# A two-layer graph network on one core: the bias sum moved from GpSimd into the projections, one place for raw scores, four stage slots

## The chip, the core and the metric

The kernel runs on one core of one Trainium2 chip. The core's engines work at the same time, each through its own list of instructions, and wait for each other by semaphores: TensorE (PE in the profile; PEld is its weight load), VectorE (DVE), ScalarE (ACT), GpSimd (POOL) and SyncE (SP), which here issues every DMA, in the order in which its list has them. The metric is the device time of one execution in microseconds (us); smaller is better.

## The reference

Two layers over x (4096 nodes by 512) and a 0/1 matrix adj (4096 by 4096), all in float32:

```python
h = jnp.maximum(_layernorm(x, axis=-1), 0.0)
# layer 0
node_att = softmax(h @ node_w, axis=0)
g = h @ edge_w
e = jnp.where(adj > 0, g @ g.T, NEG_BIG)
edge_att = softmax(e, axis=1)
x = x + (adj * (node_att * edge_att)) @ (h @ weight) + bias
# layer 1
h = jnp.maximum(_layernorm(x, axis=-1), 0.0)
x = x + relu((adj @ h) @ weight1)
```

The place of the bias is what the change is about: x + bias is a sum of two inputs, needed once per row of nodes, when the attention's product is added to it.

## The kernel before

Nodes are cut into 32 tiles of 128. Float32 products are made of float16 pairs: a high part (ScalarE writes it, scaled) and a low part, the rest (VectorE writes it), and `product` sums three products of halves over four slices of the inner dimension, so one `product` is 12 matmuls of 128 by 512.

**Projections.** Eight groups of four tiles (`GT` = 4). `project(g, ...)` is written out on PE, ACT and DVE. Its first half has four steps m: PE transposes a quarter of the normalised group g + 1 (`hT`), then makes a quarter of g (`gT`); ACT and DVE write high and low parts of both. Its second half makes four tiles of the support matrix (`s_hi`, `s_lo`). Between the halves DVE takes the row statistics of group g + 2 (`gather_stats`, 4 instructions), in the second half it normalises that group. Group 0 differs: there the transposes of group 1 stand in the second half, each between two support tiles. x arrives in two buffers `xg`, a megabyte for each group; SP loads group g + 2 once group g is normalised (L340 to L344). The results of `project(0)` in the second half are coupled: PE's transposes (1, 2) need DVE's low part (1, 0), and the first product of `project(1)` needs low part (1, 3).

**Rows.** Then 32 steps, one for each tile i of 128 nodes. With R = i // 4, PE makes the score chunks R to 7 of 512 columns (`make_scores`); scores are symmetric, so chunks beyond R are also transposed and kept in DRAM for the later rows (ACT copies the raw chunk to `raw`, PE transposes it, ACT copies it to `scoresT_sb`, SP stores it), and chunks below R are loaded. DVE adds the penalty and takes the maximum (`mask_scores`), ACT takes the exponential, DVE multiplies by adj, ACT and DVE write high and low part of each chunk into a stage slot (`p_hi_of`, `p_lo_of`), and SP transposes the slot by DMA into `pT` (`transpose_probs`). PE multiplies row i's probabilities with the supports in step i + 1 (`add_products`, 96 matmuls), and in the same step transposes the normalised result of row i - 1 (`transpose_h1`) and makes its y (`make_y`).

A step of R = 0 has eight score chunks on PE, a step of R = 7 has one. `SLOTS` says which stage slots a step may use: two up to row 19, three in rows 20 to 23, four in rows 24 to 27 and six in rows 28 to 31, where the places for raw and moved scores are free. ACT's `p_hi_of` waits for the DMA that emptied its slot.

**The bias.** SP loads x of tile i into the one buffer `x_sb` (`next_x`, after chunk 4 of step i + 1), GpSimd adds the bias (`add_bias`, L514), and DVE's `make_x1` (L934), the first thing in step i + 2, adds the attention to it. The same ACT list also casts adj to bfloat16 (`cast_adj`, L577), SP stores it, and DVE makes the penalties from it.

**Layer 1** is the second stretch of matmuls (L1192), with little on the other engines.

## Time and profile before

| | |
|---|---|
| median of 3 runs | 1861.09 us (1858.03 to 1862.14) |
| the profiled execution | 1860.47 us, span 1858.7 us |
| TensorE busy | 1816.0 us, 98% of the span |
| VectorE, ScalarE, GpSimd busy | 981.0, 657.5 and 67.6 us |
| mean DMA traffic | 174 GB/s |

The kernel is limited by one engine over nearly its whole length, so the 42.7 us in which TensorE is not busy are what a change of this kind can win, and any new idle time of TensorE is what it can lose. Busy time of the other engines says little by itself. "Idle before" beside an instruction is how long its engine did nothing before it, with what ended that.

### The profile page before, as it was taken

To read this page: it belongs to the slowest core of one execution; us is meant where nothing else is said; L and a number is where in the kernel's file an instruction comes from. 1 tells how busy PE (TensorE), PEld (TensorE's weight loads), DVE (VectorE), ACT (ScalarE), POOL (GpSimd) and SP (SyncE) were. 2 spreads that over 40 slices of the span, in tenths; PEclk is the share of its full clock that TensorE was granted. 3 is DMA by queue.
4 is the path that set the end of the run, shared out by engine and by line. 5 is a ranking of instruction groups with operands and counts; after the bars stand their busy time and mean duration, and the time that the engine had idled before them with its cause. 6 is when DMAs were issued, how large, how long until landed. Compare 5 with 4: busy or idle time off the path is not lost.

```text
span 1858.7 us, 23633 instructions
## 1 busy us (share of the span) xinstructions
PE 1816.0 (98%) x8710; PEld 867.5 (47%) x8710; DVE 981.0 (53%) x2067; ACT 657.5 (35%) x1062; POOL 67.6 (4%) x80
## 2 busy tenths in 40 slices
PE   6999979999999999999999999999899999999999
PEld 3444534444444444444444444444444444444444
DVE  7766465565556556667676887766761212200000
ACT  3322454444444445544554545554530000000000
POOL 0000000000000000000000000000000000000000
PEclk9999989999999999999999999999999999999999
DMA  5102176666677777887889999999989966744300
GB/s 180 48 32 74 63 178 172 158 181 179 171 175 183 197 182 180 192 215 191 222 206 222 233 233 260 253 253 255 251 196 241 268 188 169 201 107 115 105 17 23
DMA packets 531896, 323.85 MB, mean 174 GB/s; under 512 B 411216, under 2 KB 468560, under 8 KB 521552
## 3 DMA queue, kind: packets, MB, share of 16 engines
q1 hardware_dynamic: 531792, 322.51, 67.8%
q8 instruction: 60, 0.98, 0.2%
q14 instruction: 44, 0.36, 0.1%
HBM read 142.08 MB, written 79.69 MB: 119 GB/s over the span
## 4 chain that ended last, share of the span: by engine, by line
PE 84%; DVE 5%; DMA 4%; ACT 3%; issue 3%; SPq 0%; POOL 0%; DVEq 0%; ACTq 0%; POOLq 0%
PE banks L1060 29%; PE banks L1146 27%; PE banks L1192 24%; PE banks L1066 4%; DMA arena<-shared 2%; ACT probs L583 1%; DVE shared L722 1%; DMA x_sb<-in_x 1%; ACT shared L613 1%; DVE probs L873 1%; DVE probs L881 1%; DVE shared L855 0%; DVE stats L742 0%; ACT shared L577 0%; DMA scores_scratch<-scoresT_sb 0%
## 5 line engine op out<-in xcount | busy, mean ns | idle before, releaser
L1146 PE MATMUL banks<-s_hi,arena 128*128 128x512 f16 x2048 | 630.0, 380 | 0.0
L1146 PE MATMUL banks<-s_lo,arena 128*128 128x512 f16 x1024 | 388.7, 380 | 0.0
L1146 PEld LDWEIGHTS banks<-s_hi,arena 128*128 128x128 f16 x2048 | 200.6, 98 | 232.9 <-issue 1.5
L613 ACT ACTIVATE shared<-probs 128x512 f16<-128x512 f32 x237 | 147.2, 625 | 249.9 <-DMA arena<-shared 225.0
L722 DVE SCALAR_TENSOR_TENSOR shared<-probs,shared 128x512 f16<-128x512 f32 x237 | 165.8, 703 | 119.5 <-ACT shared L613 119.4
L1060 PE MATMUL banks<-gT_hi 128*128 128x512 f16 x576 | 219.1, 380 | 0.0
L1060 PE MATMUL banks<-gT_lo,gT_hi 128*128 128x512 f16 x576 | 219.1, 380 | 0.0
L1060 PE MATMUL banks<-gT_hi,gT_lo 128*128 128x512 f16 x576 | 219.1, 380 | 0.0
L1027 DVE TENSOR_TENSOR s_lo<-s_lo,probs 128x512 f32<-128x512 f32 x32 | 22.1, 692 | 366.1 <-ACT s_lo L691 366.1
L873 DVE CUSTOM_DVE_ANT_0 probs<-banks,shared 128x512 f32<-128x512 f32 x144 | 98.9, 691 | 195.0 <-PE banks L1060 192.6
L1192 PE MATMUL banks<-gT_hi,arena 128*128 128x512 f16 x512 | 194.0, 379 | 0.0
L1192 PE MATMUL banks<-gT_lo,arena 128*128 128x512 f16 x512 | 194.0, 379 | 0.0
L1192 PE MATMUL banks<-gT_hi,s_hi 128*128 128x512 f16 x512 | 194.0, 379 | 0.0
L1192 PE MATMUL banks<-gT_lo,s_hi 128*128 128x512 f16 x512 | 194.0, 379 | 0.0
L881 DVE TENSOR_TENSOR probs<-probs,arena 128x512 f32<-128x512 f32 x256 | 173.5, 685 | 7.6 <-ACT probs L583 7.4
L691 ACT ACTIVATE s_lo<-banks 128x512 f32<-128x512 f32 x32 | 19.1, 597 | 406.5 <-PE banks L1192 406.5
L577 ACT ACTIVATE shared<-arena 128x1024 bf16<-128x1024 f32 x128 | 134.0, 1048 | 70.9 <-DMA adj_scratch<-shared 70.4
L590 ACT ACTIVATE shared<-banks 128x512 f32<-128x512 f32 x112 | 66.8, 597 | 245.3 <-DVE chunk_max L873 244.5
L1146 PEld LDWEIGHTS banks<-s_lo,arena 128*128 128x128 f16 x1024 | 100.3, 98 | 112.7 <-issue 0.8
L583 ACT ACTIVATE probs<-probs,neg_max 128x512 f32<-128x512 f32 (+2 forms) x128 | 145.6, 1141 | 15.5 <-DVE neg_max L962 15.5
L862 DVE TENSOR_REDUCE odd_half<-arena 128x1 f32<-128x2048 uint16 x48 | 109.3, 2278 | 0.0
L873 DVE CUSTOM_DVE_ANT_0 probs<-probs,shared 128x512 f32<-128x512 f32 x112 | 76.8, 690 | 25.9 <-DMA probs<-scores_scratch 19.6
(95 smaller groups left out, 1648.8 us busy)
## 6 DMA issues: line engine op xcount, KB each, us to landing
arena<-in_adj SPq DMA_DIRECT2D x64, 1024.0 KB, 6.1
adj_scratch<-shared SPq DMA_DIRECT2D x128, 256.0 KB, 5.5
scores_scratch<-scoresT_sb SPq DMA_DIRECT2D x112, 256.0 KB, 2.3
probs<-scores_scratch SPq DMA_DIRECT2D x112, 256.0 KB, 3.7
s_lo<-in_adj SPq DMA_DIRECT2D x16, 1024.0 KB, 5.6
arena<-in_x SPq DMA_DIRECT2D x8, 1024.0 KB, 5.3
x_sb<-in_x SPq DMA_DIRECT2D x32, 256.0 KB, 3.9
x_scratch<-x_sb SPq DMA_DIRECT2D x32, 256.0 KB, 5.8
```

The source lines that it names most:

```text
L577: nc.scalar.activation(adj_16[:, q % 2], ring[n % RING][:, q % 2 * QW:(q % 2 + 1) * QW], ACT.Copy).then_inc(adj_16_made, 1)
L583: nc.scalar.activation(piece, piece, ACT.Exp, bias=neg_max[:, :], scale=1.0 / E_SCALE, accum_out=chunk_sum[:, i % 2, g:g + 1]).then_inc(ex ...
L590: nc.scalar.activation(raw[:, raw_slot(m), :], score_ps[computed(i, c) % SCORE_BANKS], ACT.Copy).then_inc(raw_made, 1)
L613: nc.scalar.activation(stage[slot][:, 0], probs[:, c * CW:(c + 1) * CW], ACT.Copy, scale=P_SCALE).then_inc(pT_hi_made, 1)
L722: nc.vector.scalar_tensor_tensor(out=to, in0=src, scalar=scale, in1=hi, op0=ALU.mult, op1=ALU.subtract).then_inc(made, 1)
L862: nc.vector.tensor_reduce(out=odd_half[:, n:n + 1], in_=ring[n % RING].bitcast(mybir.dt.uint16)[:, 0:2 * HALF:2], axis=AX.X, op=ALU.max).t ...
L873: nc.vector.tensor_tensor_reduce(piece, piece if c < R else score_ps[computed(i, c) % SCORE_BANKS], penalty[:, c // 2 % 2, c % 2 * CW:(c % ...
L881: nc.vector.tensor_tensor(piece, piece, ring[n % RING][:, c % 4 * CW:(c % 4 + 1) * CW], ALU.mult).then_inc(probs_made, 1)
L1060: last = nc.tensor.matmul(bank, stationary(a, k), moving(b, k), start=(k == 0 and n == 0), stop=(k == KD - 1 and n == 2))
L1066: last = nc.tensor.transpose(bank[:, b * P:(b + 1) * P], block_of(b), ident[:, :])
L1146: last = nc.tensor.matmul(att_ps[i % 2], pT[:, c, h, b, :], s[:, j, :], start=(j == 0 and m == 0), stop=(j == TILES - 1 and m == 2))
L1192: last = nc.tensor.matmul(banks[:, slot * GT + t, :], adjT_grp[slot][t][:, j * P:(j + 1) * P], y[:, place(j), :], start=(j == 0 and m == 0 ...
```

## The change

- `add_bias` leaves GpSimd. DVE adds the bias to x while x is in `xg`, one instruction for each tile (32 in all), and writes to `xb`, a buffer of one group in `shared`. In `project(0)` the four of group 0 stand in the first half and the four of group 1 in the second; from then on `project(g)` adds group g + 1, one in each step m.
- SP stores each group's `xb` to DRAM (`xb_scratch`) before it loads group g + 2. A new group may be written to `xb` when the store of the last has landed (`xb_out`). The loop over groups in SP's list is written out.
- In the rows `x_sb` is loaded from `xb_scratch`, and `make_x1` waits for that DMA and no longer for GpSimd. The bias itself is kept in `x_sb` during the projections.
- `raw` has one place where it had two: `raw_of` waits for the transposes of the raw chunk before it.
- The freed memory and a new buffer `more_stage` are stage slots: four in rows 0 to 23, five in rows 24 to 27, seven in rows 28 to 31.

```diff
-SLOTS = [[STAGE, STAGE + 1]] * 5 + [[STAGE, STAGE + 1, RAW + 1], [STAGE, STAGE + 1, RAW + 1, MOVED + 1],
-         [STAGE, STAGE + 1, RAW + 1, MOVED + 1, RAW, MOVED]]
+RAW, MOVED = 4, 5
+SLOTS = [[0, 1, 2, 3]] * 6 + [[0, 1, 2, 3, MOVED + 1], [0, 1, 2, 3, MOVED + 1, RAW, MOVED]]
...
+        bias_sb = x_sb
+
+        xb = shared[:, 4096:8192].bitcast(f32).rearrange("p (t d) -> p t d", t=GT)
...
-            with sp.Fori(0, (GROUPS - 2) // 2) as s:
-                for half_ in range(2):
-                    g = s * 2 + half_
+            def store_xb(g):
+                sp.wait_ge(xb_made, g * GT + GT)
+                sp.dma_start(xb_dram[g * GT:(g + 1) * GT].rearrange("t p d -> p t d"), xb).then_inc(xb_out, 16)
+
+            for g in range(GROUPS):
+                if g + 2 < GROUPS:
                     sp.wait_ge(h_made, g * GT + GT)
-                    sp.dma_start(xg[:, half_], x_groups[bass.ds(g + 2, 1)].rearrange("o p t d -> (o p) t d")
-                                 ).then_inc(xg_in[half_], 16)
+                store_xb(g)
+                if g + 2 < GROUPS:
+                    sp.dma_start(xg[:, g % 2], x_groups[g + 2]).then_inc(xg_in[g % 2], 16)
...
-            def add_bias(i):
-                pool.wait_ge(x_in, i * 16 + 16)
-                nc.gpsimd.tensor_tensor(x_sb[:, :], x_sb[:, :], bias_sb[:, :], ALU.add).then_inc(xb_made, 1)
...
-                wait_from(act, scoresT_done, raw_before(m))
-                nc.scalar.activation(raw[:, raw_slot(m), :], score_ps[computed(i, c) % SCORE_BANKS], ACT.Copy).then_inc(raw_made, 1)
+                if m == 0:
+                    act.wait_ge(xb_out, GROUPS * 16)
+                wait_from(act, scoresT_done, m)
+                nc.scalar.activation(raw, score_ps[computed(i, c) % SCORE_BANKS], ACT.Copy).then_inc(raw_made, 1)
...
+            def add_bias(g, slot, t):
+                if isinstance(g, int) and g == 0:
+                    dve.wait_ge(bias_in, 16)
+                else:
+                    dve.wait_ge(xb_out, g * 16)
+                nc.vector.tensor_tensor(xb[:, t], xg[:, slot, t], bias_sb[:, :], ALU.add).then_inc(xb_made, 1)
...
+                    if first:
+                        add_bias(0, 0, m)
+                    elif ahead is not None:
+                        add_bias(g + 1, 1 - slot, m)
...
+                    if first:
+                        add_bias(1, 1, t)
...
-                dve.wait_ge(xb_made, i + 1)
+                dve.wait_ge(x_in, i * 16 + 16)
```

SP's list at the start of the projections. Before: the loads of group g + 2 stand in a loop, right behind the first loads, and wait for the normalised group alone (`arena` holds xg).

```order
L336 DMA s_hi<-in_L1_gnn_weight 128x4x512
L338 DMA bias_sb<-in_L0_gnn_bias 128x512
L340 UNCONDITIONAL_BRANCH
L340 ISA
L344 ISA [waits h_made]
L344 DMA arena<-in_x 128x4x512
```

After:

```order
L330 DMA s_hi<-in_L1_gnn_weight 128x4x512
L332 DMA x_sb<-in_L0_gnn_bias 128x512
L336 DMA xb_scratch<-shared 128x4x512 [waits xb_made,h_made]
L343 DMA arena<-in_x 128x4x512
L336 DMA xb_scratch<-shared 128x4x512 [waits xb_made,h_made]
L343 DMA arena<-in_x 128x4x512
```

Each load of x now stands behind a store that waits for DVE's sums.

DVE's list in the middle of `project(0)`, before: the last low parts of group 0, the statistics of group 2, and the second half begins.

```order
L722 SCALAR_TENSOR_TENSOR gT_lo<-banks,gT_hi 128x512 [waits g_hi_made]
L742 BN_STATS stats<-arena 128x6 [waits hT_done,xg_in0]
L742 BN_STATS stats<-arena 128x6 x3
L769 SCALAR_TENSOR_TENSOR probs<-banks,probs 128x512 [waits hT_hi_made]
L722 SCALAR_TENSOR_TENSOR s_lo<-banks,s_hi 128x512 [waits s_hi_made,stats_made]
L747 BN_AGGR moments<-stats 128x2 x4
```

After:

```order
L775 TENSOR_TENSOR shared<-arena,x_sb 128x512 [waits bias_in]
L714 SCALAR_TENSOR_TENSOR gT_lo<-banks,gT_hi 128x512 [waits g_hi_made]
L775 TENSOR_TENSOR shared<-arena,x_sb 128x512 [waits bias_in]
L734 BN_STATS stats<-arena 128x6 [waits hT_done,xg_in0]
L734 BN_STATS stats<-arena 128x6 x3
L761 SCALAR_TENSOR_TENSOR probs<-banks,probs 128x512 [waits hT_hi_made]
L714 SCALAR_TENSOR_TENSOR s_lo<-banks,s_hi 128x512 [waits s_hi_made,stats_made]
L775 TENSOR_TENSOR shared<-arena,x_sb 128x512 [waits xb_out]
```

The sums of x and bias stand ahead of the statistics that wait for the load (`xg_in0`), and between the low parts of the second half.

ACT's list where step 0 passes to step 1, before: high parts of the probabilities (L613) with the DMA that each waits for, raw copies (L590), copies of transposed scores (L596) and casts of adj (L577).

```order
L613 ACTIVATE shared<-probs 128x512 [waits pT_in3,probs_made]
L613 ACTIVATE shared<-probs 128x512 [waits pT_in4,probs_made]
L577 ACTIVATE shared<-arena 128x1024 [waits adj_16_out0,penalty_made,ring_in0]
L613 ACTIVATE shared<-probs 128x512 [waits pT_in5,probs_made]
L577 ACTIVATE shared<-arena 128x1024 [waits adj_16_out1,penalty_made,ring_in0]
L590 ACTIVATE shared<-banks 128x512 [waits scoresT_done,masked]
L596 ACTIVATE scoresT_sb<-banks 128x512 [waits scoresT_out1,scoresT_done]
```

After:

```order
L605 ACTIVATE shared<-probs 128x512 [waits pT_in1,probs_made]
L605 ACTIVATE shared<-probs 128x512 [waits pT_in2,probs_made]
L567 ACTIVATE shared<-arena 128x1024 [waits adj_16_out0,penalty_made,ring_in0]
L605 ACTIVATE more_stage<-probs 128x512 [waits pT_in3,probs_made]
L567 ACTIVATE shared<-arena 128x1024 [waits adj_16_out1,penalty_made,ring_in0]
L582 ACTIVATE shared<-banks 128x512 [waits scoresT_done,masked]
L588 ACTIVATE scoresT_sb<-banks 128x512 [waits scoresT_out1,scoresT_done]
```

The order of the instructions is the same; each high part waits for a DMA two chunks older.

## Rows read from the trace of the kernel before

**Rows 1.** The page, part 1: busy time by engine
```profile
PE 1816.0 (98%) x8710; PEld 867.5 (47%) x8710; DVE 981.0 (53%) x2067; ACT 657.5 (35%) x1062; POOL 67.6 (4%) x80
```

**Rows 2.** Windows: PE, PEld, DVE, ACT, POOL busy; granted clock, DMA share, GB/s
```profile
230.00:300.00 70.00, 58.69 (x280) 28.62 (x278) 39.67 (x77) 35.11 (x56) 0.00 (x0) 0.93 0.75 192
300.00:560.00 260.00, 260.00 (x1288) 128.92 (x1286) 152.20 (x316) 122.95 (x202) 10.96 (x12) 1.00 0.65 167
960.00:1140.00 180.00, 178.63 (x862) 85.26 (x861) 139.87 (x296) 94.47 (x151) 9.88 (x11) 1.00 0.92 225
1140.00:1240.00 100.00, 100.00 (x479) 47.15 (x478) 71.80 (x176) 49.18 (x77) 5.67 (x7) 1.00 1.05 262
1240.00:1340.00 100.00, 94.91 (x446) 43.38 (x444) 70.83 (x174) 48.37 (x77) 6.46 (x7) 1.00 1.01 260
1340.00:1430.00 90.00, 86.32 (x400) 39.50 (x398) 41.05 (x100) 23.43 (x38) 5.99 (x7) 0.98 0.88 198
```

**Rows 3.** Timeline of project(0), by start: us, us taken, engine, line
```profile
13.34 53.78 SPq L344 DMA_DIRECT2D arena<-in_x  x4
...
35.09 2.46 DVE L742 BATCH_NORM_STATS2 stats<-arena 128x6 f32<-128x512 f32 x4
...
38.28 0.63 PE L1066 MATMUL banks<-ident,arena 128*128 128x128 f32 x4
...
44.17 0.69 DVE L769 SCALAR_TENSOR_TENSOR probs<-banks,probs 128x512 f16<-128x512 f32 x1
...
44.98 2.76 PE L1060 MATMUL banks<-probs,shared 128*128 128x512 f16 x12
```

**Rows 4.** DMA issues: engine, count, KB each, median us from issue to landing
```profile
arena<-in_x SPq DMA_DIRECT2D x8, 1024.0 KB, 5.3
x_scratch<-x_sb SPq DMA_DIRECT2D x32, 256.0 KB, 5.8
...
out<-s_lo SPq DMA_DIRECT2D x32, 256.0 KB, 2.7
```

**Rows 5.** Groups by line: busy us, mean ns of one, idle before and its releaser
```profile
L514 POOL TENSOR_TENSOR x_sb<-x_sb,bias_sb 128x512 f32<-128x512 f32 x32 | 41.0, 1281 | 508.9 <-DMA x_sb<-in_x 508.9
...
L1027 DVE TENSOR_TENSOR s_lo<-s_lo,probs 128x512 f32<-128x512 f32 x32 | 22.1, 692 | 366.1 <-ACT s_lo L691 366.1
```

**Rows 6.** Timeline of project(1), between its halves
```profile
58.92 2.47 DVE L742 BATCH_NORM_STATS2 stats<-arena 128x6 f32<-128x512 f32 x4
...
62.30 5.35 PE L1060 MATMUL banks<-arena,probs 128*128 128x512 f16 x24 [0.29 <-DVE s_lo L722]
```

**Rows 7.** Timeline where step 0 passes to step 1, ACT, SP and PE
```profile
246.55 0.63 ACT L613 ACTIVATE shared<-probs 128x512 f16<-128x512 f32 x1 [3.53 <-DMA arena<-shared]
...
249.84 0.54 SPq L392 DMA_DIRECT2D adj_scratch<-shared  x1
...
252.66 1.06 ACT L577 ACTIVATE shared<-arena 128x1024 bf16<-128x1024 f32 x1 [0.90 <-DMA adj_scratch<-shared]
...
254.92 1.09 PE L1066 MATMUL banks<-ident,shared 128*128 128x128 f32 x4 [7.44 <-ACT scoresT_sb L596]
```

**Rows 8.** Timelines of rows 28 to 31: transposes of h1 on PE, and their suppliers
```profile
1254.24 0.55 DVE L907 TENSOR_SCALAR h_sb<-x_sb,moments,rstd 128x512 f32<-128x512 f32 x1
...
1257.34 0.27 PE L1066 MATMUL banks<-ident,h_sb 128*128 128x128 f32 x1
...
1284.97 0.66 PE L1066 MATMUL banks<-ident,h_sb 128*128 128x128 f32 x4 [1.13 <-DVE h_sb L907]
...
1301.51 0.75 DVE L934 SCALAR_TENSOR_TENSOR x_sb<-banks,row_fac,x_sb 128x512 f32<-128x512 f32 x1 [2.77 <-POOL x_sb L514]
...
1331.38 1.06 ACT L577 ACTIVATE shared<-arena 128x1024 bf16<-128x1024 f32 x1 [4.31 <-DMA adj_scratch<-shared]
...
1374.30 0.66 PE L1066 MATMUL banks<-ident,h_sb 128*128 128x128 f32 x4 [1.73 <-DVE h_sb L907]
...
1398.11 0.60 PE L1066 MATMUL banks<-ident,h_sb 128*128 128x128 f32 x4
```

More of the change, by code:

```diff
@@ L40 @@
 SCORE_BANKS = 3
-STAGE, RAW, MOVED = 0, 2, 4
-SLOTS = [[STAGE, STAGE + 1]] * 5 + [[STAGE, STAGE + 1, RAW + 1], [STAGE, STAGE + 1, RAW + 1, MOVED + 1],
-         [STAGE, STAGE + 1, RAW + 1, MOVED + 1, RAW, MOVED]]
+RAW, MOVED = 4, 5
+SLOTS = [[0, 1, 2, 3]] * 6 + [[0, 1, 2, 3, MOVED + 1], [0, 1, 2, 3, MOVED + 1, RAW, MOVED]]
 MASKED_EARLY = 4
@@ L75, in is_moved @@
     return c > i // SUPER
-def raw_slot(m):
-    return m % 2 if RAW + 1 not in SLOTS[moved_at(m) // SUPER] else 0
 def moved_slot(m):
@@ L88, in moved_at @@
     return next(i for i in range(TILES) if moved(i + 1, (i + 1) // SUPER + 1) > m)
-def raw_before(m):
-    return max([k + 1 for k in range(m) if raw_slot(k) == raw_slot(m)], default=0)
 def moved_before(m):
@@ L135, in build_program @@
     scores_dram = nc.dram_tensor("scores_scratch", (TILES, P, N), f32, kind="Internal").ap()
+    xb_dram = nc.dram_tensor("xb_scratch", (TILES, P, D), f32, kind="Internal").ap()
     x1_dram = nc.dram_tensor("x1_scratch", (TILES, P, D), f32, kind="Internal").ap()
     x_groups = x.rearrange("(g t p) d -> g p t d", t=GT, p=P)
-    x_tiles = x.rearrange("(t p) d -> t p d", p=P)
     adj_tiles = adj.rearrange("(t p) n -> t p n", p=P)
@@ L162, in build_program @@
         h1T = sb("h1T", [P, 2, KD, P], f16)
-        bias_sb = sb("bias_sb", [P, D], f32)
+        more_stage = sb("more_stage", [P, 2 * CW], f16)
         ident = sb("ident", [P, P], f32)
@@ L197, in build_program @@
         penalty = shared[:, 2048:4096].bitcast(bf16).rearrange("p (s n) -> p s n", s=2)
-        raw = shared[:, 6144:8192].bitcast(f32).rearrange("p (s n) -> p s n", s=2)
-        stage = ([shared[:, 4096 + 1024 * k:5120 + 1024 * k] for k in range(2)] + [raw[:, k].bitcast(f16) for k in range(2)]
+        raw = shared[:, 7168:8192].bitcast(f32)
+        stage = ([shared[:, 4096 + 1024 * k:5120 + 1024 * k] for k in range(3)] + [more_stage[:, :], raw.bitcast(f16)]
                  + [scoresT_sb[:, k].rearrange("p b n -> p (b n)").bitcast(f16) for k in range(2)])
@@ L274, in build_program @@
         xb_made = sem("xb_made")
+        xb_out = sem("xb_out")
         score_done = sem("score_done")
@@ L352, in load_x @@
             def load_x(i):
-                sp.dma_start(x_sb[:, :], x_tiles[i]).then_inc(x_in, 16)
+                sp.dma_start(x_sb[:, :], xb_dram[i]).then_inc(x_in, 16)
             sp.wait_ge(h_made, TILES)
@@ L357, in _ @@
             load_adj(1)
+            sp.wait_ge(xb_out, GROUPS * 16)
             load_x(0)
@@ L505, in _ @@
                 nc.gpsimd.tensor_tensor(rough[:, :], var_eps[:, :], half[:, :], ALU.pow).then_inc(rough_made, 1)
-            pool.wait_ge(bias_in, 16)
             def rough_of(i):
@@ L510, in rough_of @@
                 nc.gpsimd.tensor_tensor(rough[:, 0:1], var_eps[:, 0:1], half[:, 0:1], ALU.pow).then_inc(rough_made, 1)
-            def add_bias(i):
-                pool.wait_ge(x_in, i * 16 + 16)
-                nc.gpsimd.tensor_tensor(x_sb[:, :], x_sb[:, :], bias_sb[:, :], ALU.add).then_inc(xb_made, 1)
-            add_bias(0)
-            for i in range(2, TILES + 2):
-                rough_of(i - 2)
-                if i - 1 < TILES:
-                    add_bias(i - 1)
+            for i in range(TILES):
+                rough_of(i)
         @block.scalar
@@ L607, in p_hi_of @@
                     R = i // SUPER
-                    if slot in (RAW, RAW + 1):
-                        act.wait_ge(scoresT_done, max(m + 1 for m in range(moved(i, R + 1)) if raw_slot(m) == slot - RAW))
+                    if slot == RAW:
+                        act.wait_ge(scoresT_done, sum(CHUNKS - 1 - r // SUPER for r in range(TILES)))
                     if slot in (MOVED, MOVED + 1):
@@ L1124, in transpose_scores @@
                 wait_from(pe, scoresT_made, m)
-                transposed(scoresT_ps, lambda b: raw[:, raw_slot(m), b * P:(b + 1) * P], scoresT_done)
+                transposed(scoresT_ps, lambda b: raw[:, b * P:(b + 1) * P], scoresT_done)
             def transpose_h1(i):
```

## The prediction

> **What bounds the kernel now.** I read part 1 of the page first: TensorE is busy 98% of the span [rows 1], so everything else counts only where TensorE waits for it. Then the windows, for where it does wait. In rows 0 to 19 it does not: 260.00 us busy of 260 between 300 and 560 us [rows 2]. What work the other engines gain or lose there costs nothing. It waits in four places: 11.3 us (70 less 58.69) where step 0 passes to step 1; 1.4 us (180 less 178.63) as rows 20 to 23 begin; none in rows 24 to 27; 5.1 and 3.7 us in rows 28 to 31 [rows 2]; and at the start. The question is which of these the change fills, and whether it opens a new one. I then read timelines of the projections, which the change loads, and of the three places.
>
> **Part 1: the load of x behind the store, in project(0).** Before, SP issues the load of group 2 at 13.34 us; DVE starts that group's statistics at 35.09 without a wait; PE makes the transposes (1, 2) at 38.28, DVE the low part (1, 3) at 44.17 and PE the first product of project(1) at 44.98, 0.1 us after that low part ends [rows 3]. DVE has no idle time in between, so this stretch has no cover: what DVE gains in lateness here, PE gains.
>
> Now the load is issued after the store of xb, which waits for the four sums of group 0. A sum is a TENSOR_TENSOR of 128x512 float32, 0.69 us alone by a like instruction [rows 5], 0.6 us where others follow (4 statistics in 2.46 us [rows 3]). The first fits into a gap; three push the end of the first half by 1.8 us: DVE is done with the fourth at 35.09 + 1.8 = 36.9, and SP issues the store at 37.0, the load half a us later. When does the load land? One megabyte of x lands 5.3 us after its issue, 256 KB of output 2.7 us [rows 4]; so 0.75 MB more take 2.6 us, 1 MB more 3.5, and the load lands 5.3 + 3.5 = 8.8 us after the store's issue, at 45.8. Bounds: 42.8 if the store cost the load nothing (5.3 us from its own issue), 47.6 if they go fully one after the other (2 x 5.3). I take 45.8, since both go through the same 16 DMA engines, otherwise empty then. The statistics start at 45.9, **10.8 us late**.
>
> The Trainium skill, "DMA: Bandwidth & Descriptors", section "Anatomy of one DMA", gives about 2.0 us fixed plus the bytes at 436 GB/s (a fit for another kind of queue). By an estimate from that page the two would need 2.0 + 2 x 2.4 = 6.8 us, and the sum below would be 2 us smaller. The trace has 5.3 us for one megabyte where the page's fit gives 4.4 [rows 4], so I stay with the rows.
>
> Three sums of group 1 stand in the second half ahead of low part (1, 3): 3 x 0.6 = 1.8 us. The low part comes at 44.17 + 12.6, and the first product of project(1) is **12.5 us late** (bounds 9.5 and 14.3, from the landing).
>
> **Part 2: TensorE's clock after that gap.** PE will be idle from about 38.3 to 49 us (45.9, plus 2.5 of statistics and a low part). After the 7.44 us gap at 254.92 its transposes took 1.09 us where they take 0.60 at full clock [rows 7, 8], and that window's granted clock is 0.93 [rows 2]: 70 x 0.07 x 2 = 9.8 us at 1.2 GHz, about half of it while idle, the other half work at half pace, so 2.4 us lost. Here DVE is later than PE and hides part: with the first support after the gap at half pace, the last of the group ends about 1 us after DVE would have let project(1) start. **+1.1 us** (0 to 2.4).
>
> **Part 3: the other groups.** In project(1) PE waits 0.29 us at 62.30 for the first low part behind the statistics that start at 58.92 [rows 6]: no slack there. The sum of step 3 stands ahead of the statistics (+0.6); the other three find room, since in each step DVE has four instructions of 0.6 us where PE has a product (2.6 us: half of the 5.35 for two [rows 6], less the overlap) and the transposes. Groups 2 to 5 have the same place, so 4 x 0.6 = **+2.4** (0 to 2.4). In project(1) the first sum must also wait for the store of group 1, issued just before: it lands 5.3 us later [rows 4], and DVE reaches the sum about as long after, having made the low part of w1 in between. I take twice the step, **+1.2** (0.6 to 3: a quarter of this megabyte took 5.8 us in the crowded rows [rows 4]). Groups 6 and 7 gather nothing: 0. The load of adj behind the last store moves some 12 us later and has as much room before its first cast.
>
> Projections: 12.5 + 1.1 + 1.2 + 2.4 = **+17.2 us** (10 to 22). The next stretch has PE busy throughout, so nothing downstream absorbs it.
>
> **Part 4: from step 0 to step 1.** ACT's high part of chunk 5 waited 3.53 us for the DMA that emptied its slot; that goes. But the last wait there is another: PE waited 7.44 us at 254.92 for a copy that ACT makes after the last cast of adj, and that cast, at 252.66, waited for SP's store issued at 249.84 [rows 7]. SP issues that store behind the transpose of chunk 5, so it can go out up to 3.53 us sooner; but SP has other issues ahead of it in its list (the transpose of chunk 4, two stores of scores), which don't move, so I take half, 1.7 us. The store lands 2.8 us after its issue as before (252.66 less 249.84), and PE resumes 1.7 us sooner. Part of that is work at 1.2 GHz instead of idleness: **-1.2 us** (0 to -13.7: the 11.3 idle and the 2.4 lost to the clock). If the cover is off, the next limit is DVE's chain of low parts.
>
> **Part 5: rows 20 to 23.** Four slots for three: of the 1.4 us there [rows 2] I take **-1.2** (0 to -1.4).
>
> **Part 6: rows 28 to 31.** Four steps took 1374.30 - 1257.34 = 116.96 us. The step without scores took 1398.11 - 1374.30 = 23.81 [rows 8]; with one product more (2.6) PE needs 26.4, four times 105.6: **11.4 us are lost** here, more than PE's idle rows show (8.8). The cause is DVE's own turn: h1 was ready 2.55 us ahead of PE at 1257.34 (1254.24 + 0.55), then no longer. So DVE's four turns took 116.96 + 2.55 = 119.5, or 29.9 each. In each turn x is loaded, GpSimd adds 1.28 us [rows 5], and DVE, which has waited 2.77 us for it, starts make_x1 0.1 us later [rows 8]. The change takes 1.37 us out of a turn: 28.5, four times 114.0; less the lead of 2.6, PE is 114.0 - 105.6 - 2.6 = 5.8 us late instead of 11.4. **-5.6 us.** Bounds: 0 if another wait steps in (ACT's cast at 1331.38 waits 4.31 us for its store [rows 8], and ends about 1.3 us before DVE needs it, so it is next), -11.4 if DVE keeps up. The slots, six to seven, change nothing here; ACT's waits are not for them. The dearer raw copy (one place) is free: PE transposes chunk c - 1 while DVE masks chunk c, so the place is empty by then.
>
> **The sum.** 17.2 - 1.2 - 1.2 - 5.6 = +9.2. The profiled execution took 1860.47 us, 0.6 less than the median of the runs; with +9.2 it gives 1869.7, on the median 1870.3. I forecast **1870 us**, slower by 0.5%.
>
> **Rivals.**
> - *Faster: the chunk chain was held by its slots alone.* Place: step 0 to 1 and rows 28 to 31. For it: ACT's wait of 3.53 us at a moment when PE waits for ACT [rows 7]. Against: the cast that waits for its own store [rows 7]. Price: all of parts 4 to 6, -13.7 - 1.4 - 11.4 = -26.5, against 17.2: 1851 us. It decides once the rows give back more than 17.2 + 3.7, that is four fifths of all that there is. Chance 0.07.
> - *Within the noise: DVE keeps up in rows 28 to 31.* The shorter turn also leaves a larger lead from rows 24 to 27, and all 11.4 come back: 17.2 - 1.2 - 1.2 - 11.4 = +3.4, 1864 us. For it: in 1140 to 1240 us PE never waits [rows 2]. Against: after that stretch the lead was only 2.55 us [rows 8], and DVE can't mask scores that PE hasn't made, which bounds it. Chance 0.13.
> - *Slower still: the last rows give nothing.* DMA share is 1.01 to 1.05 there [rows 2]; if x is no later than the stores of adj behind which the casts wait, the 1.37 us are found again at the cast. With the upper values of part 3: 17.2 + 1.8 - 1.2 = +17.8, 1878 us. Chance 0.12.
> - *The change does not move the load*: excluded, SP's list shows it behind the store, and the store needs DVE's sums.
>
> **Chances.** Forecast 0.68, rivals 0.07, 0.13 and 0.12. The forecast's own spread is the landing (-3 to +1.8) and part 6 (about 3 either way), so 1865 to 1875. A measurement here can tell about 0.2%, 3.7 us. Slower: the forecast and the third, 0.80. Same: the second, 0.12. Faster: 0.08. The range leaves out the first rival and most of the third: 1863 to 1877.
>
> **What would show each step.** Part 1: DVE's first BATCH_NORM_STATS2 of group 2 waits about 9 us for the DMA of x, and PE has one gap of about 10 us near 40 to 50 us; without it I am wrong by most of the sum. Part 2: the window of 45 to 60 us has a granted clock below 1. Part 3: PE's waits for s_lo grow from 0.3 to about 0.9 us, five of them. Part 4: ACT's waits for the transposing DMA, 225 us in all, are mostly gone, yet PE still waits over 4 us near the passage to step 1 (17 us later than before). Part 6: DVE's make_x1 waits for the DMA of x, by about as much as it did, and the four steps take about 111 us. The forecast fails if PE's gaps in the last rows vanish, or if the store and the load overlap.

## The result: slower by 0.6%, and the profile after

The changed kernel takes 1871.87 us (median of 4 runs, 1869.84 to 1874.13), the kernel before 1861.09; the ratio is 1.0058 (95% interval 1.0046 to 1.0070). The forecast was 1870, slower. The profiled execution took 1869.84 us, its span is 1868.1.

The page, part 1, of the changed kernel. TensorE's busy time has hardly moved (1816.0 in [rows 1]), the span is 9.4 us longer, so the time went into idleness; GpSimd's 41 us of sums are gone:

```profile
PE 1817.2 (97%) x8710; PEld 868.5 (46%) x8710; DVE 997.1 (53%) x2099; ACT 656.0 (35%) x1062; POOL 26.8 (1%) x48
```

To see where, take the start of one and the same instruction in both timelines. The table has the lateness against before at six such points: the first product of `project(1)`, the first matmul of the rows, and four transposes of h1.

| point | before, us | after |
|---|---|---|
| first product of project(1) | 44.98 | +13.02 |
| rows begin | 194.28 | +16.51 |
| first transposes of h1 (step 2) | 321.69 | +15.34 |
| transposes in step 18, then in step 20 | 973.10, 1042.72 | +15.34, +13.53 |
| transposes in step 27 | 1257.34 | +13.53 |
| transposes in step 31, and the end | 1374.30, 1858.68 | +9.37, +9.37 |

Between those points nothing changes: from step 2 to 18 it is 651.41 us in both, from step 20 to 27 214.62, and from step 31 to the end the same to 0.01 us. These are single profiles, that of the changed kernel of its shortest execution, those with few slots in experiment 2 of their kernels' longest; a second one of the changed kernel stands there too.

Project(0) in the timeline of the changed kernel (start, us taken, engine, line; in brackets the idle time before and what ended it), against [rows 3]:

```profile
37.72 0.37 SPq L336 DMA_DIRECT2D xb_scratch<-shared  x1
38.13 0.51 SPq L343 DMA_DIRECT2D arena<-in_x  x1
...
46.31 2.47 DVE L734 BATCH_NORM_STATS2 stats<-arena 128x6 f32<-128x512 f32 x4 [8.68 <-DMA arena<-in_x]
...
49.52 1.09 PE L1071 MATMUL banks<-ident,arena 128*128 128x128 f32 x4 [10.45 <-DVE probs L761]
...
50.40 3.90 PE L1065 MATMUL banks<-arena,probs 128*128 128x512 f16 x12
...
57.19 0.68 DVE L761 SCALAR_TENSOR_TENSOR probs<-banks,probs 128x512 f16<-128x512 f32 x1
...
58.00 2.76 PE L1065 MATMUL banks<-probs,shared 128*128 128x512 f16 x12 [0.23 <-DVE probs L761]
...
64.56 0.69 DVE L775 TENSOR_TENSOR shared<-arena,x_sb 128x512 f32<-128x512 f32 x1 [1.28 <-DMA xb_scratch<-shared]
```

VectorE, which had no wait here, now waits 8.68 us for x; the statistics begin at 46.31, **11.22 us late**. TensorE's gap is 10.45 us. The transposes behind it take 1.09 us and the product after them 3.90, where the next ones take 0.60 and 2.75. At 58.00, the first product of `project(1)`, TensorE waits for VectorE again (0.23 us). VectorE has no idle time from 46.31 to the end of the row at 57.19: from the statistics to that row it takes 10.88 us where it took 9.08 [rows 3], which is three sums of 0.60 more. The last row is the first sum of `project(1)`, which waits 1.28 us for the store of group 1. The DMA issues (KB each, median us from issue to landing): the loads of groups 2 to 7 now go out right behind a store, and their median went from 5.3 [rows 4] to 7.8:

```profile
arena<-in_x SPq DMA_DIRECT2D x8, 1024.0 KB, 7.8
xb_scratch<-shared SPq DMA_DIRECT2D x8, 1024.0 KB, 5.3
```

TensorE's waits from 40 to 215 us: for the first low part of the supports it waits 4.6 us in five times, the longest 1.3. Before, one such wait was 0.29 [rows 6]:

```profile
PE banks L1065 <- DVE s_lo L714: 4.6, 5, 1.3
```

Windows of the changed kernel (length, PE, PEld, DVE, ACT, POOL busy, granted clock, DMA share, GB/s), shifted by some 14 us against [rows 2]. Idle of TensorE: 4.75 us in the first; 9.2 against 11.3 in the passage from step 0 to step 1; none against 1.4 as rows 20 to 23 begin; 3.2 and 2.9 against 5.1 and 3.7 in rows 28 to 31:

```profile
45.00:60.00 15.00, 10.25 (x46) 5.28 (x47) 12.88 (x30) 4.32 (x6) 1.01 (x1) 0.74 0.02 9
245.00:315.00 70.00, 60.76 (x286) 29.69 (x284) 40.88 (x78) 35.84 (x58) 0.00 (x0) 0.93 0.76 192
...
974.00:1154.00 180.00, 180.00 (x873) 86.75 (x872) 140.17 (x296) 94.18 (x151) 3.25 (x6) 1.00 0.92 224
1154.00:1254.00 100.00, 100.00 (x477) 46.93 (x475) 72.87 (x178) 49.28 (x77) 1.63 (x3) 1.00 1.01 266
1254.00:1354.00 100.00, 96.83 (x453) 44.12 (x451) 71.73 (x176) 51.42 (x81) 2.17 (x4) 1.00 1.00 258
1354.00:1444.00 90.00, 87.06 (x410) 40.18 (x411) 39.19 (x96) 20.51 (x34) 1.63 (x3) 1.00 0.91 211
```

The passage from step 0 to step 1, against [rows 7]. ACT's high part of a chunk no longer waits for the DMA that empties its slot, but the casts of adj still wait for their stores, and TensorE waits 5.60 us where it waited 7.44:

```profile
261.76 0.63 ACT L605 ACTIVATE shared<-probs 128x512 f16<-128x512 f32 x1 [0.20 <-DVE probs L886]
...
264.42 1.06 ACT L567 ACTIVATE shared<-arena 128x1024 bf16<-128x1024 f32 x1 [2.03 <-DMA adj_scratch<-shared]
...
268.57 1.06 ACT L567 ACTIVATE shared<-arena 128x1024 bf16<-128x1024 f32 x1 [2.57 <-DMA adj_scratch<-shared]
...
270.75 1.09 PE L1071 MATMUL banks<-ident,shared 128*128 128x128 f32 x4 [5.60 <-ACT scoresT_sb L588]
```

Over the whole kernel ScalarE's waits show the same (us in total, times, longest). The two lines of before, then the one of after; the wait for the transposing DMA (`arena<-shared`) is gone from its list, and the wait for the stores of adj has taken its place:

```profile
ACT shared L613 <- DMA arena<-shared: 225.0, 104, 7.6
ACT shared L577 <- DMA adj_scratch<-shared: 70.4, 22, 5.4
```

```profile
ACT shared L567 <- DMA adj_scratch<-shared: 208.8, 64, 5.6
```

Rows 28 to 31, against [rows 8]: three of the transposes of h1. TensorE still waits for h1, four times for 2.8 us in all (0.61, 0.22, 1.53 and 0.43) where it was 6.5 (1.1 to 1.9):

```profile
1270.87 0.60 PE L1071 MATMUL banks<-ident,h_sb 128*128 128x128 f32 x4
...
1297.98 0.66 PE L1071 MATMUL banks<-ident,h_sb 128*128 128x128 f32 x4 [0.61 <-DVE h_sb L912]
...
1355.40 0.66 PE L1071 MATMUL banks<-ident,h_sb 128*128 128x128 f32 x4 [1.53 <-DVE h_sb L912]
```

The four steps from 1270.87 take 112.80 us, before 116.96.

### The profile page after: what moved, and what is told of

The parts are those of the page before. It is cut to its first block, busy times and chain, and to the rows that moved or that the text cites. A ratio compares the mean times of both kernels' runs of the same rounds, so it can differ in the third digit from the quotient of the medians.

```text
span 1868.1 us, 23625 instructions
## 1 busy us (share of the span) xinstructions
PE 1817.2 (97%) x8710; PEld 868.5 (46%) x8710; DVE 997.1 (53%) x2099; ACT 656.0 (35%) x1062; POOL 26.8 (1%) x48
## 4 chain that ended last, share of the span: by engine, by line
PE 86%; DVE 4%; DMA 4%; ACT 3%; issue 2%; SPq 1%; POOL 0%; DVEq 0%; ACTq 0%; POOLq 0%
PE banks L1151 29%; PE banks L1065 29%; PE banks L1197 24%; PE banks L1071 4%; DMA adj_scratch<-shared 2%; DMA probs<-scores_scratch 1%; ACT probs L573 1%; SPq L377 1%; DVE stats L734 1%; ACT shared L567 1%; DVE shared L714 0%; DMA arena<-in_x 0%; DVE h1T L755 0%; DVE shared L775 0%; DVE gT_lo L714 0%
## 5 line engine op out<-in xcount | busy, mean ns | idle before, releaser
L714 DVE SCALAR_TENSOR_TENSOR shared<-probs,shared 128x512 f16<-128x512 f32 x182 | 124.9, 688 | 47.1 <-ACT shared L605 47.0
L605 ACT ACTIVATE shared<-probs 128x512 f16<-128x512 f32 x182 | 112.8, 623 | 59.2 <-DVE probs L886 56.1
```

Of the source, the lines that this page charges most:

```text
L605: nc.scalar.activation(stage[slot][:, 0], probs[:, c * CW:(c + 1) * CW], ACT.Copy, scale=P_SCALE).then_inc(pT_hi_made, 1)
L714: nc.vector.scalar_tensor_tensor(out=to, in0=src, scalar=scale, in1=hi, op0=ALU.mult, op1=ALU.subtract).then_inc(made, 1)
```

## The experiments

Each kernel was timed beside the kernel before on the same chip; ratios are against that. "Rows begin" and the other points are those of the table above, from the one profiled execution of each kernel.

**1. The load ahead of the store.** The changed kernel, with two issues of SP swapped:

```diff
-                store_xb(g)
                 if g + 2 < GROUPS:
+                    sp.wait_ge(xb_made, g * GT + GT)
                     sp.dma_start(xg[:, g % 2], x_groups[g + 2]).then_inc(xg_in[g % 2], 16)
+                store_xb(g)
```

> The changed kernel, with each load of x issued ahead of the store of xb in SyncE's list (it still waits for the four sums that read its buffer). My theory: the two megabytes are moved one behind the other, so the load of group 2 lands 5.3 us after its own issue instead of 8.2, near 43.4 us of the span instead of 46.3, and the first product of project(1) comes about 3 us sooner, 10 us behind the kernel before instead of 13.0. The store of group 1 then lands later and the first sum of project(1) waits some 3 us longer, which may give back 1 to 2 us. Time 1869 to 1870 us, the changed kernel 1871.9. Rival, the two transfers share the DMA engines freely and the landing is a latency of its own: the load lands at 46 us as before, and nothing changes but the longer wait in project(1): 1872 to 1873.

1873.65 us, ratio 1.0078 (1.0058 to 1.0097): no gain. I had expected 1869 to 1870; the load did land earlier, but the store took more back than that. The first product of project(1) came 1.9 us earlier than in the changed kernel (+11.13), but the rows began 3.5 us later (+19.96). Its timeline:

```profile
37.48 0.37 SPq L343 DMA_DIRECT2D arena<-in_x  x1
37.89 0.51 SPq L336 DMA_DIRECT2D xb_scratch<-shared  x1
...
43.87 2.47 DVE L735 BATCH_NORM_STATS2 stats<-arena 128x6 f32<-128x512 f32 x4 [6.47 <-DMA arena<-in_x]
...
58.28 0.51 SPq L336 DMA_DIRECT2D xb_scratch<-shared  x1
...
66.85 0.69 DVE L776 TENSOR_TENSOR shared<-arena,x_sb 128x512 f32<-128x512 f32 x1 [5.06 <-DMA xb_scratch<-shared]
...
68.81 0.72 PE L1072 MATMUL banks<-ident,arena 128*128 128x128 f32 x4 [3.89 <-DVE probs L762]
```

The load is 1.8 us faster from its own issue to the statistics (6.4 us instead of 8.2), and the store pays for it: the first sum of `project(1)` waits 5.06 us for the store issued at 58.28, the low part behind that sum comes late, and TensorE waits 3.89 us. In either order the second of the two is in about 9 us after the first was issued (46.31 less 37.72 is 8.6 with the store first; 66.85 less 58.28, and 0.4 between the issues, is 9.0 with the load first): the order only decides who pays.

**2. Before's number of slots**, in the changed kernel; run twice, in two sessions.

```diff
-SLOTS = [[0, 1, 2, 3]] * 6 + [[0, 1, 2, 3, MOVED + 1], [0, 1, 2, 3, MOVED + 1, RAW, MOVED]]
+SLOTS = [[0, 1]] * 5 + [[0, 1, 3]] + [[0, 1, 3, MOVED + 1], [0, 1, 3, MOVED + 1, RAW, MOVED]]
```

> The changed kernel with as many stage slots as the kernel before had (two in rows 0 to 19, three, four and six after that); the sums on VectorE and the one place for raw scores stay. My theory: the slots alone gave the 1.2 us of the passage to step 1 and the 1.8 us of rows 20 to 23, and nothing in rows 28 to 31, where the 4.2 us come from the sum that left GpSimd. So 3.0 us slower than the changed kernel, 1874 to 1875 us, and the four steps of rows 28 to 31 take 112 to 114 us as there. Rival, the slots carry the last rows too: those four steps go back to about 117 us and the time to 1879.

> The changed kernel with the number of slots of before (two up to row 19, three, four, six), again. If the slots are worth the 1.2 us of the passage to step 1: 1.2 us above the changed kernel beside it, and the passage shows no gain again. If they were worth the 3 us more that the single profile showed in rows 28 to 31: 4 us or more above it. If nothing: within 0.5 us.

First session: 1871.62 us, ratio 1.0055 (1.0039 to 1.0072), as the changed kernel. Second: 1873.71 (1869.97 to 1875.08), 1.8 us above the changed kernel beside it, whose text and result are:

> The changed kernel as it is, again, as the measure for its neighbours here: 1870.5 to 1873 us; the four steps of rows 28 to 31 within 2 us of the first profile's 112.8 if a single profile can be trusted there.

1871.91 us, ratio 1.0051 (1.0037 to 1.0065). In both profiles with the few slots the passage gives back nothing (0.04 and 0.00 us from "rows begin" to the transposes of step 2); with the new slots it gives back 1.17 and 1.37. In this family of kernels that part goes with the slots (two more with the new slots, kernels 8 and 9 below, give back 0.73 each). In rows 28 to 31 the four steps take 116.04 and 115.37 us with few slots, 112.80 and 114.11 with the new, 2.2 us less on the mean. That is no measure of the slots. The profiled executions with few slots took 1875.74 and 1875.08 us where their medians are 1871.62 and 1873.71, and the first one of the changed kernel took 1869.84 where its median is 1871.87. Seven profiles of kernels with the very same rows as the changed one (the changed kernel twice and kernels 1, 4, 5, 6 and 7) read 112.80 to 116.35, and the medians with few slots lie 0.25 below and 1.8 above: a share of the slots in rows 28 to 31 is possible and not shown.

The second profile of the changed kernel also lost 1.40 us at step 27, where the first lost nothing. From step 20 to the end it gave back 1.47 us against the kernel before, the first 4.16; its end is 11.5 us late, not 9.4.

**3. One place for raw scores, in the kernel before.**

```diff
 def raw_slot(m):
-    return m % 2 if RAW + 1 not in SLOTS[moved_at(m) // SUPER] else 0
+    return 0
```

> The kernel before with a single place for raw scores and nothing else changed. My theory: the place is empty again before the next raw chunk is masked, so the passage to step 1, the rows and the total stay within 0.5 us of the kernel before, 1861 us. Rival, the raw copy now waits for TensorE's transposes and holds up ScalarE's list where VectorE is behind TensorE (rows 20 to 23, 0.6 us a step) and at the passage to step 1: 1 to 4 us slower.

1862.37 us (10 runs), ratio 1.0004 (0.9991 to 1.0018): no cost that can be told. From step 18 to step 20 it takes 68.04 us, where before takes 69.61 and the changed kernel 67.81.

**4. All sums by GpSimd in the projections**, right behind its rough root of each group, load first. VectorE's sums are gone.

```diff
+            for g in range(GROUPS):
                 pool.wait_ge(var_made, g + 1)
                 nc.gpsimd.tensor_tensor(rough[:, :], var_eps[:, :], half[:, :], ALU.pow).then_inc(rough_made, 1)
+                if g < POOL_SUMS:
...
+                    for t in range(GT):
+                        nc.gpsimd.tensor_tensor(xb[:, t], xg[:, g % 2, t], bias_sb[:, :], ALU.add).then_inc(xb_made, 1)
```

> The changed kernel with the sums of x and bias made by GpSimd during the projections, those of a group right behind its rough reciprocal root, and the load of x ahead of the store in SyncE's list. GpSimd is idle there; a sum takes it 1.28 us. My theory: the sums of group 0 are done near 24.5 us, the load of group 2 lands near 30, before VectorE asks for it at 35, and no sum stands in VectorE's list: the 16.5 us of the projections go and what the rows won, 1.2 + 1.8 + 4.2 = 7.2 us, stays: 1854 us on the median, 0.4% faster than the kernel before. Rivals: GpSimd's sums slow VectorE, or delay the rough roots that VectorE's normalisation waits for (up to 5 us a group where they collide): 1858 to 1866 us.

1885.49 us, ratio 1.0129 (1.0108 to 1.0150), 31 us off my expectation. What it was made for it showed: the first product of project(1) is only 0.91 us late, so the 13 us of the changed kernel were VectorE's sums and the wait for x behind them (1.8 us for three sums, 11.2 for the late x). But the rows began 27.5 us late. Its timeline in one group:

```profile
64.72 4.93 POOL L513 TENSOR_TENSOR shared<-arena,x_sb 128x512 f32<-128x512 f32 x4
64.77 1.24 DVE L728 TENSOR_TENSOR newton<-rough 128x4 f32<-128x4 f32 x1 [0.28 <-POOL rough L506]
66.04 1.19 DVE L730 TENSOR_TENSOR newton<-newton,var_eps 128x4 f32<-128x4 f32 x1
...
67.26 1.20 DVE L732 TENSOR_SCALAR newton<-newton 128x4 f32<-128x4 f32 x1
68.49 1.18 DVE L735 TENSOR_TENSOR rstd<-newton,rough 128x4 f32<-128x4 f32 x1
...
69.70 1.91 DVE L758 TENSOR_SCALAR arena<-arena,moments,rstd 128x512 f32<-128x512 f32 x4
...
71.75 0.65 PE L1076 MATMUL banks<-ident,arena 128*128 128x128 f32 x4 [3.19 <-DVE arena L758]
```

While GpSimd runs four sums, four instructions of VectorE on 128x4 elements take 1.2 us each, the time of one sum (4.93 / 4 = 1.23). GpSimd's own sums keep theirs. TensorE waits 3.19 us for what comes behind VectorE's four, and 3.1 to 3.7 us in each of five groups (16.3 us in total). In the window of 75 to 195 us the granted clock is 0.91 here, the second row, and 1.00 in the next kernel, the third:

```profile
PE banks L1076 <- DVE arena L758: 16.3, 5, 3.7
...
75.00:195.00 120.00, 105.98 (x478) 50.49 (x477) 85.10 (x164) 29.52 (x52) 23.66 (x20) 0.91 0.26 87
...
75.00:195.00 120.00, 119.13 (x584) 58.09 (x583) 77.80 (x178) 35.87 (x63) 24.75 (x20) 1.00 0.29 98
```

By the clock, about 21.6 us (120 x 0.09 x 2) of that window were at 1.2 GHz, nearly all of it work at half pace: some 10 us, an estimate. With the waits that is nearly the whole lateness of 27.5.

**5. GpSimd's sums a little later.** One more wait than in 4:

```diff
+                    pool.wait_ge(h_made, g * GT + GT)
                     for t in range(GT):
```

> The kernel in which GpSimd makes all 32 sums, with one wait more: the sums of a group start only when VectorE has normalised that group. Theory: the 27.5 us by which the rows started late came from VectorE's Newton steps on the rough root (1.2 us each where a sum ran beside them) and from its two-input product of the logits (up to 1.78 us in place of 0.68); the Newton steps are now clear of the sums, only the logits product still meets them, where VectorE has room in each step, so the rows start 1 to 5 us late and the time is 1856 to 1860 us. Rival: whatever VectorE does beside GpSimd's sums is slowed (or the late load and store set the pace), and the rows start more than 15 us late, 1870 us or more.

1857.54 us, ratio 0.9976 (0.9966 to 0.9986): 28 us less than kernel 4, and as expected. The same stretch:

```profile
49.01 5.85 POOL L514 TENSOR_TENSOR shared<-arena,x_sb 128x512 f32<-128x512 f32 x4 [7.93 <-DMA xb_scratch<-shared]
...
50.14 0.69 DVE L765 SCALAR_TENSOR_TENSOR h1T<-arena,h_sb 128x512 f32<-128x512 f32 x1
...
64.63 0.16 DVE L729 TENSOR_TENSOR newton<-rough 128x4 f32<-128x4 f32 x1 [0.29 <-POOL rough L506]
64.83 0.16 DVE L731 TENSOR_TENSOR newton<-newton,var_eps 128x4 f32<-128x4 f32 x1
65.03 0.17 DVE L733 TENSOR_SCALAR newton<-newton 128x4 f32<-128x4 f32 x1
65.23 0.16 DVE L736 TENSOR_TENSOR rstd<-newton,rough 128x4 f32<-128x4 f32 x1
...
67.48 4.95 POOL L514 TENSOR_TENSOR shared<-arena,x_sb 128x512 f32<-128x512 f32 x4 [2.89 <-DVE arena L759]
```

The Newton steps take 0.16 us again, and the rows begin 0.77 us late. Ahead of kernel 4's first long wait of TensorE, at 71.75 us, its stores and loads went out at most 0.5 us later than here (its store of group 2 at 55.80, here at 55.35), so it was not they that cost the 27 us. The product of the logits (L765) takes its plain 0.69 us beside a sum, while GpSimd's four then take 5.85 us in place of 4.95: here GpSimd was the one that gave way.

**6. GpSimd makes only the sums of groups 0 and 1** (`POOL_SUMS = 2` in kernel 4, VectorE makes the rest, one in each step). **7. Besides, VectorE's four sums in steps 0 to 2:**

```diff
-                    if not first and ahead is not None and POOL_SUMS < GROUPS:
-                        add_bias(g + 1, 1 - slot, m)
+                    if not first and ahead is not None and m < KD - 1:
+                        for t in ((0,), (1,), (2, 3))[m]:
+                            add_bias(g + 1, 1 - slot, t)
```

> The changed kernel with the eight sums of groups 0 and 1 made by GpSimd right behind its rough root of the group, and the load of group g + 2 issued ahead of the store; the sums of groups 2 to 7 stay with VectorE in the four steps. Theory: the 13.0 us at the first product of project(1) come from the statistics that wait for x, so they shrink to below 1.5 us, as in the kernel where GpSimd made all sums (+0.9); the sums of groups 2 to 7 cost what they cost before, +3.5 us from there to the start of the rows, since GpSimd makes no sum beside VectorE there; the rows give back 7.1 as in the changed kernel: 0.9 + 3.5 - 7.1 = -2.7, 1858 us. Rival (the late store of group 1, not the load, sets the pace after project(0)): rows start 8 to 9 us late as with the load first alone, 1863 us or more. A second rival: GpSimd's eight sums slow VectorE in project(0) as all thirty-two slowed it, +6 us or more at the first product of project(1).

> The kernel before it, with VectorE's four sums of a group in steps 0 to 2 (one, one and two) instead of one in each of steps 0 to 3, so that none stands between the last low part and the statistics. Theory: the 0.6 us in each of five groups go (PE's wait for the first low part of the supports is back at 0.3 us), and the rows start 2.4 to 3 us earlier than in the kernel before it: 1855 us. Rival: step 2 with two sums is now too full and TensorE waits for its low part there; then nothing is won, 1858 us.

1858.21 us, ratio 0.9988 (0.9979 to 0.9997), and 1856.30 us, ratio 0.9978 (0.9969 to 0.9987). Rows begin +4.06 (from +1.04 at the first product of project(1)) and +0.92 (from +0.92). The wait in project(1), first in kernel 6, then in kernel 7:

```profile
63.94 4.28 PE L1070 MATMUL banks<-arena,probs 128*128 128x512 f16 x19 [0.89 <-DVE s_lo L723]
```

```profile
63.22 5.14 PE L1071 MATMUL banks<-arena,probs 128*128 128x512 f16 x23 [0.29 <-DVE s_lo L723]
```

So a sum between the last low part and the statistics costs 0.56 to 0.60 us in each of five groups, and nothing one step earlier.

**8. x a chunk earlier**, in kernel 7 and in the changed kernel:

```diff
-                    if c == 4 and i >= 2:
+                    if c == 3 and i >= 2:
                         next_x(i - 1)
```

> The kernel before it, with x of the next tile loaded after chunk 3 of SP's step instead of after chunk 4. Theory of the prediction's part 6: in rows 28 to 31 the turn is x's DMA, make_x1, h1; with x loaded a chunk (some 2.5 us) earlier the turn gets shorter, make_x1 no longer waits for x, and the four steps go from 112.8 us towards 105.6, 3 to 7 us less: 1850 to 1852 us. Rival: the turn in these rows is the chain of casts, adj stores and masks, and x is only late beside it: the four steps stay within 1 us, 1855 us.

> The changed kernel with one edit: x of the next tile is loaded after chunk 3 of SP's step instead of after chunk 4. Theory of the prediction's part 6: 3 to 7 us less in rows 28 to 31, 1865 to 1869 us. Rival (chain of casts, adj stores and masks sets the turn): 1871 to 1873 us, as without the edit, though make_x1 no longer waits for x.

1855.49 us (ratio 0.9982, 0.9973 to 0.9991; kernel 7 beside it has 0.8 us more by the median and the lower ratio, 0.9978), and 1871.40 (1.0069, 1.0055 to 1.0083), where the changed kernel had 1871.87 and 1871.91 in other sessions: no difference that can be told, where part 6 of the prediction asked for 3 to 7 us. VectorE's groups from 300 to 1440 us (busy, mean ns, idle before and its releasers), first of the changed kernel, then with x early:

```profile
L878 DVE CUSTOM_DVE_ANT_0 probs<-probs,shared 128x512 f32<-128x512 f32 x112 | 77.1, 689 | 31.9 <-DMA probs<-scores_scratch 25.5 <-DVE shared L860 0.5
...
L939 DVE SCALAR_TENSOR_TENSOR x_sb<-banks,row_fac,x_sb 128x512 f32<-128x512 f32 x32 | 24.0, 751 | 47.1 <-PE banks L1151 32.5 <-DMA x_sb<-xb_scratch 11.3 <-issue 3.3
```

```profile
L878 DVE CUSTOM_DVE_ANT_0 probs<-probs,shared 128x512 f32<-128x512 f32 x112 | 77.1, 689 | 39.1 <-DMA probs<-scores_scratch 33.5 <-DVE shared L860 0.5
...
L939 DVE SCALAR_TENSOR_TENSOR x_sb<-banks,row_fac,x_sb 128x512 f32<-128x512 f32 x32 | 24.0, 750 | 34.1 <-PE banks L1151 34.0
```

`make_x1` no longer waits for x (11.3 us to none), and the masks wait 8.0 us more for the loads of scores. VectorE is busy 741 us of these 1140 in both, so its idleness has only changed its name.

**9. GpSimd back in the rows.** The changed kernel; GpSimd adds x to itself between x's DMA and `make_x1`, so the result holds x twice and only the time is of use.

```diff
+            def pass_x(i):
+                pool.wait_ge(x_in, i * 16 + 16)
+                nc.gpsimd.tensor_tensor(x_sb[:, :], x_sb[:, :], x_sb[:, :], ALU.add).then_inc(xb_made, 1)
...
-                dve.wait_ge(x_in, i * 16 + 16)
+                dve.wait_ge(xb_made, TILES + i + 1)
```

> The changed kernel with GpSimd put back into the rows: it adds x to itself between x's DMA and make_x1 (so x counts twice in the output), which costs its 1.3 us in each turn, as the bias did before. Theory of part 6 (GpSimd's pass is what rows 28 to 31 gave back): about 5 us more, 1876 to 1878 us. Rival (the turn is closed by other waits, and loading x a chunk sooner changed nothing for that reason): within 1 us of the changed kernel, 1871 to 1873 us.

1872.68 us, ratio 1.0061 (1.0047 to 1.0075): 0.8 us above the changed kernel beside it, not 5; the four steps take 114.24 us against 114.11. The pass took 1.12 us on the mean. The chain of waits from 1255 to 1395 us, shares by line, of before, of the changed kernel, and of this one:

```profile
by line: issue 20.3%; DMA x_sb<-in_x 13.5%; PE banks L1146 12.5%; ACT probs L583 7.7%; DVE probs L873 6.5%; DVE probs L881 5.6%; DVE shared L722 5.1%; DVE shared L855 4.2%; ACT shared L613 2.9%; DVE scoresT_sb L722 2.8%; ACT shared L577 2.0
```

```profile
by line: DMA probs<-scores_scratch 17.3%; issue 13.1%; DMA adj_scratch<-shared 12.1%; ACT probs L573 9.0%; SPq L377 7.0%; PE banks L1151 5.9%; DVE shared L714 4.1%; DVE probs L878 3.8%; ACT shared L567 3.8%; DVE probs L886 3.4%; ACT shared 
```

```profile
by line: issue 20.8%; ACT probs L580 9.1%; DMA x_sb<-xb_scratch 8.2%; PE banks L1158 5.7%; DVE probs L885 5.4%; PE banks L1072 4.8%; DVE probs L893 4.7%; SPq L377 4.1%; DVE shared L721 3.8%; ACT shared L574 3.4%; DMA adj_scratch<-shared 3.4
```

With GpSimd between them the load of x stands on the chain with 13.5% and 8.2% (19 and 11 of 140 us). Without, it has fallen below what the line shows (4.6% in the second profile of the changed kernel), and the loads of scores (17.3%) and the stores of adj (12.1%) have taken its place, at nearly the same length. Both profiles with few slots have the loads of scores on the chain too (14.2% and 18.0%), so this exchange came with GpSimd's leaving and not with the slots.

## Why the prediction was right, and the step of it that failed

**The sum.** Forecast +9.2 on the profiled execution, measured +9.4 in the spans; in the medians +10.8 and, repeated, +9.5; the second profile's span is +11.5. The sign came from parts 1 to 3, the projections: forecast +17.2, measured +16.5. That the total came out within 0.2 us is luck: against the first profile the parts missed by -0.7 (projections), 0.0, -0.6 and +1.4, and these cancel.

**Part 1, the load of x: right.** Statistics 11.2 us late for 10.8. From the store's issue at 37.72 the load landed in 8.6 us, for 8.8 by the rows. The fit in the Trainium skill ("DMA: Bandwidth & Descriptors", "Anatomy of one DMA") gave 6.8 us by my estimate, 1.8 less than measured, so here the rows were the better guide. The three sums of group 1 took the 1.8 us forecast. Kernels 4 to 7 show the cause: without those sums and that wait 0.8 to 1.0 us are left of 13.0.

**Part 2, the clock: seen, but it cost nothing here, for +1.1.** The granted clock of 45 to 60 us is 0.74, a mean between the levels of 1.2 and 2.4 GHz, and the product behind the gap took 3.90 us for 2.75. But TensorE still waited 0.23 us for VectorE at the first product of project(1), and VectorE's lateness had grown by 1.80 us since the statistics, all of it the three sums. The cover that I had named as a part hid the whole. In kernel 1, where that product took 4.86 us, the lateness grew by 2.35 us, 0.55 more than the sums, which by this difference is what the clock cost there.

**Part 3, the other groups: right to 0.1 us.** +3.49 for 3.6. The waits for `s_lo`, 1.2 us in four before, are now 1.3, three of 0.9 and one of 0.6, and in kernel 7 the wait in project(1) is 0.29 again. The group behind the late store cost 1.0 us, for the 1.2 that I took; its first sum waits 1.28 us for that store. In kernel 1, where the store came last, the same wait was 5.06 us, beyond the 3 us that were my upper bound with the store in front.

**Part 4, step 0 to 1: right in this kernel**, -1.17 and -1.37 for -1.2, absent in both profiles with the few slots. But with the same slots kernels 4, 6 and 7 lost 0.3 to 1.4 us in this stretch, while kernel 5 and kernel 7 with x early gave back 1.28 and 1.10. What decides that is open.

**Part 5, rows 20 to 23: the gain was there (-1.8 for -1.2), its cause is open.** All ten profiles with the new slots take 67.81 us from step 18 to step 20. The four without take 67.81 and 68.98 (few slots), 68.04 (the kernel before with one raw place) and 69.61 (before). So the slots are not needed for the gain, but only with them is it there each time; 69.61 is the highest of all and the one that the -1.8 is counted from.

**Part 6, rows 28 to 31: the step that failed**, although its size hid that: -4.2 in the profile for -5.6 (-2.9 in the second, which had just lost 1.4). I had put "-5.6 us" down to GpSimd's 1.37 us leaving a turn of x's load, GpSimd and `make_x1`, and said that the slots "change nothing here". Put back, GpSimd's pass costs 0.8 us by the medians and 1.5 by the means, not 5, and x a chunk earlier gains nothing that can be told. The turn was there, and the chains show x on it; but a second chain, of scores' loads and adj's stores, stood right behind it, so that what left the turn could not be multiplied by four. I had named such a follower as the bound of 0, priced it at the cast of adj, and then taken the value near the middle. Between before and after the four steps gave back about 3 us on the mean of two profiles each (116.96 and 115.84 with one raw place, 112.80 and 114.11). How that divides between GpSimd and the slots is not shown: profiles of the same rows lie up to 3.5 us apart.

**The rivals.** The first (the slots held everything, 1851) would have needed 20.9 us back; 7.1 came, in the second profile 4.7. "DVE keeps up" would have needed 11.4 in rows 28 to 31. "The last rows give nothing" was nearer in its reason, the wait found again elsewhere, than my own part 6, but too dear in its price; its sum also counts only one of parts 4 and 5, and with both it is 16.6 us, 1877.

**The version that beats both.** The bias in the projections was not the mistake; VectorE's sums ahead of one store and load were, and their order alone doesn't mend it (kernel 1). With groups 0 and 1 on GpSimd and VectorE's sums ahead of the last step, it takes 1856.30 us, and 1855.49 with x early: 0.2% below before. Kernel 5, with all sums on GpSimd but later, does as well (1857.54 us, ratio 0.9976).

## What to carry to other kernels

Work that seems free by an engine's busy share is dear where it delays an issue in another queue: four sums in VectorE's list, 2.8 us, made the next statistics 11 us late, because a store waited for them and a load stood behind that store. Before a gain is multiplied by the number of turns, look for the chain that is second and how far behind it stands; a wait that shifts from one releaser to another at constant idle time is its mark. And where profiles of the same code differ by 1.3 to 3.5 us in the stretch at issue, a cause worth 1 us is settled by an edit timed many times in the same session, not by a profile.

## What the runs showed of the hardware

I had not expected how GpSimd and VectorE hold each other up. A 128x4 instruction of VectorE, 0.16 us alone, took 1.2 us, a whole sum of GpSimd, while GpSimd ran 128x512 sums from SBUF. There are four of them in each of five groups; what waited behind them, 16.3 us of TensorE, and the lower granted clock that followed, some 10 us, are what kernels 4 and 5 differ in, 27 us at the start of the rows. Beside GpSimd's sums VectorE's low parts, with one input from `banks` (PSUM), kept their 0.69 us and its statistics, with one input from SBUF, their 0.68. Where both had long instructions, sometimes VectorE took longer (the logits' product 1.78 us for 0.68, kernel 4), sometimes GpSimd (four sums 5.85 us for 4.95, kernel 5). The Trainium skill, "SBUF — State Buffer", section "Who interferes with whom", says that the two engines share a pair of ports as an exclusive lock for a whole instruction, which VectorE needs when it has two inputs in SBUF or runs in a two-port mode, and that whoever comes first has it. The trace agrees: the instructions that took longer have two inputs in SBUF, all but the TENSOR_SCALAR (L732, 1.20 us for 0.17), which has one; in which mode that one ran no row shows. In this kernel one wait on GpSimd, worth 28 us, kept the short instructions clear of its sums.
